# Two attentions of an eight-image chain in one block, with the work of the first one's end and the second one's start interleaved

### What is the reference?

```python
t = t + _L2_attn_ref(_ln_t(t), ...)   # 4 heads, SiLU of squared causal scores, position term, norm, gate
t = t + _L2_ffn_ref(_ln_t(t), ...)    # experts choose tokens:
    # probs = softmax over the 1024 tokens of x @ gate_w.T + gate_b, 16 experts
    # top 8 tokens of each expert, pooled = sum of value * token
    # out = W2 . gelu(W1 . pooled), scattered back to the 8 tokens, weighted
t = t + _L3_attn_ref(_ln_t(t), ...)   # 4 heads, softmax over all 1024 keys
t = t + _L3_ffn_ref(_ln_t(t), ...)    # 8 experts, top 2 of each token
```

### What was edited?

Both attentions become classes whose engine programs are generators that yield after every step, and one block runs them: the first attention's stages up to 7, then its stages 8 and 9 (48 steps, the drain) interleaved with the 16 steps of window -1, then windows 0 to 8. Window -2 and stage 10 are gone. The first choice is made one stage earlier. Image 0 of the second attention is prepared in stage 8 ("ahead"), with VectorE and ScalarE; POOL does images 1 on, image 1 and 2's layer norm and image 1's splitting among the drain's steps. The second choice's logits are taken in windows -1 and 0, its picks in window 0 and its outputs in window 1; its copies out of PSUM go to ScalarE, its arithmetic to POOL. The second attention's large buffers and its PSUM banks are now views of the first one's. Extra TensorE products whose results are not read stand in stage 8 and behind the first block's statistics.

```diff
-        UNREAD = (7, 5, 9)
+        UNREAD = (7, 5, 16)
-B_FIRST, B_LAST = -2, B + 2
+B_FIRST, B_LAST = -2, B + 1
-UNREAD_AT = {(B_FIRST, 0): 14, (B_FIRST, 14): 6, (B_FIRST + 1, 10): 18}
+UNREAD_AT = {(B_FIRST, 0): 14, (B_FIRST, 14): 6, (B_FIRST + 1, 10): 18, (B, 16): 10, (B, 22): 16}
-CHOOSING = {"first": B - 1, "second": B, "third": B + 1}
+CHOOSING = {"first": B - 2, "second": B - 1, "third": B, "ahead": B}
-FIRST, LAST = -2, B
+FIRST, LAST = -1, B
-CHOICE_MISC = {FIRST + 1: {1: ("cP",), 4: ("cQ",), 6: ("cD",), 8: ("cH",)},
-               FIRST + 2: {1: ("cO",), 5: ("cU",), 8: ("cS0",), 12: ("cS1",)}}
+CHOICE_MISC = {FIRST: {14: ("cG",)},
+               0: {0: ("cL0",), 1: ("cL1",), 9: ("cP",), 11: ("cQ",), 14: ("cD",), 15: ("cH",)},
+               1: {1: ("cO",), 3: ("cU",), 5: ("cS0",), 7: ("cS1",)}}
+PICKS = {11: range(0, 2), 12: range(2, 3), 13: range(3, 4), 14: range(4, 5)}
...
 # ScalarE, first attention
-                    if "second" in st.on and n == LAG:
+                    if "second" in st.on and n == 2:
                         act.preload_act_table(ACT.Exp)
                         choice.exponential(act, 0)
+                        act.preload_act_table(ACT.Silu)
+                    if "third" in st.on and n == LAG:
                         act.preload_act_table(ACT.Gelu)
+                        act.wait_ge(m_read, Stage(B - 1).read("cH"))
+                        choice.activate(act, 0, choice.hid[:, :, :].rearrange("p e b -> p (e b)"))
+                        act.preload_act_table(ACT.Exp)
...
 # POOL, window -1
+            def opening(silu_steps):
+                win = Window(FIRST)
+                pool.wait_ge(kept.cleared, 9)
+                advance(silu_steps, 10)
+                clear()
+                advance(silu_steps, 14)
+                next_norm(1, (ahead.taken, 1))
+                next_norm(2, (s_used, win.s_done("xlT")))
+                advance(silu_steps, 6)
+                split_first(win)
+                advance(silu_steps, 18)
+                split_second(win)
+                shift_parts(0, 0, 0)
+                pool.wait_ge(s_used, win.s_done("cG"))
+                choice.bias_logits(pool)
...
 # VectorE, windows
-                    if win.w == FIRST and m in (1, 3):
-                        take_logits(m // 2)
-                    if win.w == FIRST and m == 19:
-                        choice.pick(dve, 1, range(5))
+                    if win.w == 0 and m in PICKS:
+                        choice.pick(dve, 1, PICKS[m])
...
+                    if win.w == 0 and m == 5:
+                        dve.wait_ge(s_used, win.s_done("cL1"))
                         choice.find_peak(dve)
...
+DRAIN = {4: 24, 5: 25, 6: 26, 7: 28, 8: 29, 9: 31, 10: 32, 11: 33, 12: 47, 13: 48}
+        def through(silu_body, soft_body):
+            full_stages(silu_body)
+            drain, opening, done = drain_steps(silu_body), soft_body(Window(FIRST)), 0
+            for a in range(GROUPS):
+                until = DRAIN.get(a, done)
+                advance(drain, until - done)
+                done = until
+                advance(opening, 1)
+            for _ in drain:
+                pass
+            full_windows(soft_body)
```

More of the change, by code:

```diff
@@ L552, in norm_place @@
 def norm_place(st):
[L553 to L559, removed]
+    return NORM_PLACE["early" if "past early" in st.on else "late" if "prev" in st.on else "last"]
 class SiluConstants:
@@ L926, in activate, with __init__, sem @@
         act.activation(self.hid[:, :, :].rearrange("p e b -> p (e b)"), at[:, 0:NE * G], ACT.Gelu).then_inc(self.hid_made, 1)
-def silu_attention_layer(nc, t, kept, tokens, later, choice):
-    with ExitStack() as ctx:
+class Preparation:
+    def __init__(self, nc, ctx):
+        def sem(name):
+            return ctx.enter_context(nc.semaphore("e_" + name))
+        self.ln_step, self.ln_square, self.ln_var, self.xl_made = (
+            sem("ln_step"), sem("ln_square"), sem("ln_var"), sem("xl_made"))
+        self.split_step, self.rest_made, self.spread_made, self.v_made = (
+            sem("split_step"), sem("rest_made"), sem("spread_made"), sem("v_made"))
+        self.ones_made, self.turned, self.taken = sem("ones_made"), sem("turned"), sem("taken")
+Q_SIDE, K_SIDE = 0, 1
+SHIFT = 6
+FROM_HIGH = ((1, Q_SIDE), (4, Q_SIDE), (2, K_SIDE), (5, K_SIDE))
+FROM_MIDDLE = ((2, Q_SIDE), (1, K_SIDE))
+class SiluAttention:
+    def __init__(self, nc, ctx, t, kept, tokens, later, choice, ahead):
         def sb(name, shape, dt=F32):
@@ L1050, in body, with gpsimd @@
                             turned, 16)
-            over_stages(body)
-        @block.gpsimd
-        def _(pool):
+                if "ahead" in st.on:
+                    sp.wait_ge(ahead.ones_made, 2)
+                    sp.wait_ge(ahead.split_step, 4)
+                    sp.wait_ge(ahead.spread_made, 7)
+                    for side in (1, 0):
+                        sp.dma_start_transpose(qkT[:, 0, side, :, :, :].rearrange("p j g t -> p (j g) t"),
+                                               parts[:, side, :, :, :, :].rearrange("p j h s d -> p (j h s d)")).then_inc(
+                            ahead.turned, 16)
+            return body
+        def gpsimd(pool):
             pool.memset(v_pad[:, :, :, :, :], 0.0).then_inc(cleared, 1)
@@ L1106, in body @@
                         select(p, 23)
+                    if "second" in st.on and n == 9:
+                        ones_ahead()
+                    if "ahead" in st.on:
+                        if n == 14:
+                            square_ahead()
+                        if n == 15:
+                            normalise_ahead()
+                        if n == 20:
+                            spread_ahead()
                     if "own" in st.on and n - 1 in SELECTED:
@@ L1162, in weigh, with take_ahead, repeat_ahead @@
                                    scale=1.0 / D).then_inc(weighed, 2)
+                def take_ahead(a):
+                    act.wait_ge(m_made, st.made(f"s{a}"))
+                    act.activation(qkv_ahead[:, :, 4 * a:4 * a + 4, :].rearrange("p k r c -> p r k c"),
+                                   p_m[st.bank(f"s{a}")][:, 0:4 * 3 * C].rearrange("p (r k c) -> p r k c", k=3, c=C),
+                                   ACT.Copy).then_inc(ahead.taken, 1)
+                def repeat_ahead(slots, source, ready):
+                    act.wait_ge(ahead.split_step, ready)
+                    for s, side in slots:
+                        act.activation(parts[:, side, :, :, s, :], parts[:, side, :, :, source, :], ACT.Copy).then_inc(
+                            ahead.spread_made, 1)
                 def silu_qkv(a):
@@ L1318, in project_out, with turn_ahead, project_ahead @@
                     ins.then_inc(m_made, 1)
+                def turn_ahead():
+                    arrived(ahead.xl_made, 1)
+                    at = seat("sX")
+                    for a in range(2):
+                        ins = pe.transpose(at[:, a * P:(a + 1) * P],
+                                           xl[:, 4 * a:4 * a + 4, :].rearrange("p j c -> p (j c)"), ident[:, :])
+                    ins.then_inc(m_made, 1)
+                def project_ahead(a):
+                    if a == 0:
+                        pe.wait_ge(later.const_in, later.N_CONST)
+                        pe.wait_ge(later.bias_step, BiasStaging.STEPS)
+                        arrived(ahead.taken, 1)
+                    at = seat(f"s{a}")
+                    lo, n = later.BIAS["qkv"]
+                    pe.matmul(at[:, 0:n], later.ones[:, :], later.bias[:, lo:lo + n], start=True, stop=False,
+                              skip_group_check=True)
+                    pe.matmul(at[:, 0:n], xlT_ahead[:, a, :], later.w_in[:, :, :].rearrange("p r f -> p (r f)"),
+                              start=False, stop=True, skip_group_check=True).then_inc(m_made, 1)
                 def choose(name):
@@ L1507, in choose @@
                             choice.pool_own(dve, 0)
-                        if n == 23:
+                        if n == 20:
                             take("cD")
[L1510 to L1519, removed]
@@ new lines, in drained @@
+                def drained(n):
+                    if n == 3:
+                        copy_o(0)
+                    if n == 8:
+                        copy_cat(0)
+                        copy_o(1)
+                    if n == 9:
+                        take("cO")
+                    if n == 10:
+                        copy_cat(1)
+                    if n == 11:
+                        take("cU")
+                        dve.wait_ge(m_read, st.read("o1"))
+                        wait(dve, normed_made, p)
+                        dve.tensor_reduce(total2[:, :], cat[:, st.place("prev", 3), :, :], X, ALU.add).then_inc(ln2_step, 1)
+                    if n == 12:
+                        take("cS0")
+                    if n == 13:
+                        take("cS1")
```

(127 more changed lines are left out.)

561 lines of the change are left out of this document (311 added, 250 removed).

### What did one profiled run look like?

The page is one execution under the profiler, slowest core; times in us unless marked ns, Lnnn a source line. Parts: engine busy times, 40 slices in busy tenths (PEclk is TensorE's granted clock), DMA queues, the critical chain, the costliest instruction groups (busy, mean ns, idle before and its releaser), DMA issues.

```text
span 907.8 us, 19413 instructions; the slowest of 8 cores (897.5 to 907.8 us)
## 1 busy us (share of the span) xinstructions
PE 728.3 (80%) x5451; PEld 290.5 (32%) x5451; DVE 653.4 (72%) x1217; ACT 577.6 (64%) x934; POOL 463.6 (51%) x680
## 2 busy tenths in 40 slices
PE   1379668698898898757388999999999999999863
PEld 1343233244344344226141333232222222222211
DVE  6455364886787774663568899999999999999313
ACT  1223218888888987950111778887878887877851
POOL 8330346867778776741634242556474745423231
PEclk9999787898999999975555999999999999999995
DMA  8700144221220220000113030303021313111100
GB/s 267 207 3 10 49 80 80 53 32 23 54 52 3 47 48 1 2 1 1 25 23 58 14 59 13 60 18 58 16 52 20 59 20 59 13 20 13 18 7 7
DMA packets 111415, 37.26 MB, mean 41 GB/s; under 512 B 105985, under 2 KB 108306, under 8 KB 111314
## 3 DMA queue, kind: packets, MB, share of 16 engines
q1 hardware_dynamic: 110720, 35.97, 19.5%
q10 hardware_dynamic: 594, 0.05, 0.0%
HBM read 12.94 MB, written 2.10 MB: 17 GB/s over the span
## 4 chain that ended last, share of the span: by engine, by line
PE 35%; DVE 8%; issue 4%; ACT 2%; POOL 1%; DMA 1%; DVEq 0%; SPq 0%; ACTq 0%; POOLq 0%
PE d_p_o L2229 11%; PE d_p_k L2251 8%; PE d_p_s L2214 7%; DVE d_peaks L2390 6%; PE d_p_s L2323 2%; PE d_p_s L2198 2%; PE d_p_s L2293 1%; PE d_p_k L2278 1%; PE d_p_s L2284 1%; ACT d_wt L2111 1%; DMA d_qkT<-d_parts 1%; POOL d_rstd L2018 1%; PE d_p_s L2301 0%; PE d_p_s L2311 0%; PE d_p_k L829 0%
## 5 line engine op out<-in xcount | busy, mean ns | idle before, releaser
L2390 DVE TENSOR_REDUCE d_peaks<-d_p_k 128x1 f32<-128x512 f32 x512 | 321.9, 683 | 28.2 <-PE d_p_k L2251 26.2
L2111 ACT ACTIVATE d_wt<-d_p_s 128x512 f32<-128x512 f32 x512 | 274.0, 605 | 66.8 <-PE d_p_s L2214 64.0
L2251 PE MATMUL d_p_k<-d_qkT 64*128 64x512 bf16 x512 | 171.5, 398 | 15.7 <-DVE d_peaks L2390 11.9
L2214 PE MATMUL d_p_s<-d_qkT 64*128 64x512 bf16 x512 | 152.6, 381 | 1.5 <-ACT d_wt L2111 0.5
L1161 ACT ACTIVATE b_wt<-b_sq 128x2048 f32<-128x2048 f32 (+3 forms) x96 | 140.2, 1488 | 2.7 <-PE b_p_o L1243 2.3
L2229 PE MATMUL d_p_o<-d_wt,d_v_pad 128*32 128x512 f32 x1024 | 136.2, 604 | 0.9 <-ACT d_wt L2111 0.8
L1067 POOL TENSOR_TENSOR b_sq<-b_sq 128x1024 f32<-128x1024 f32 (+1 forms) x64 | 110.0, 1739 | 36.6 <-DVE b_sq L1401 36.6
L1145 ACT ACTIVATE b_sq<-b_p_s 128x1024 f32<-128x1024 f32 (+2 forms) x128 | 93.5, 762 | 41.9 <-PE b_p_s L1230 40.4
L1230 PE MATMUL b_p_s<-b_qkT 64*128 64x512 bf16 (+3 forms) x384 | 64.8, 344 | 36.5 <-DVE b_sq L1401 30.0
L1243 PE MATMUL b_p_o<-b_wt,b_v_pad 128*32 128x512 f32 (+3 forms) x768 | 87.2, 529 | 0.5 <-ACT b_wt L1161 0.4
L2251 PEld LDWEIGHTS d_p_k<-d_qkT 64*128 64x128 bf16 x512 | 41.2, 94 | 142.2 <-issue 135.9
(11 more groups left out here) (320 smaller groups left out, 1078.1 us busy)
## 6 DMA issues: line engine op xcount, KB each, us to landing
a_w<-in_L_conv_W SPq DMA_DIRECT2D x16, 512.0 KB, 13.2
a_xt<-in_x SPq DMA_DIRECT2D x4, 256.0 KB, 5.2
t<-a_rows SPq DMA_DIRECT2D x4, 256.0 KB, 2.3
b_x_in<-t SPq DMA_DIRECT2D x8, 128.0 KB, 3.5
out<-d_result SPq DMA_DIRECT2D x8, 128.0 KB, 2.3
bc_hankel<-in_pos_ext SPq DMA_DIRECT2D x1, 512.0 KB, 12.5
d_qkT<-d_parts SPq DMA_TRANSPOSE x32, 4.5
bias_whole<-in_b_late SPq DMA_DIRECT2D x1, 456.0 KB, 3.6
```

Source lines behind the costliest of these rows:

```text
L2111: act.activation(wt[:, (EXPS * o + n) % RING, :], tile(n)[:, :], ACT.Exp, scale=SCALE).then_inc(s_used, 1)
L2214: pe.matmul(seat(n)[:, :].rearrange("p (j t) -> p j t", t=P), qkT[rows, win.slot("own"), 1, kb, h // 2, :], qkT[rows, win.slot("own"), 0, ...
L2251: pe.matmul(free_bank((m, r))[:, :].rearrange("p (j t) -> p j t", t=P), qkT[rows, slot, 0, j, g, :], qkT[rows, slot, 1, half * J // 2:(hal ...
L2390: dve.tensor_reduce(peaks[:, n, r:r + 1], bank((m, r))[:, :], X, ALU.max).then_inc(k_used, 1)
```

### How long did it take before?

| | |
|---|---|
| time, median of 3 runs | 906.98 us (904.34 to 907.98) |
| the profiled execution, its own time | 909.3 us |
| its span, slowest of 8 cores | 907.8 us (others from 897.5) |
| busy: TensorE, VectorE, ScalarE, POOL | 728.3, 653.4, 577.6, 463.6 us |

### Faster or slower?

New time over old: 0.9851, so faster.

The changed kernel takes 893.39 us (median of 4, 891.49 to 896.74) against 907.17 for the kernel before in the same runs: 0.9851 of it, 95% interval 0.9830 to 0.9872, so 13.8 us faster. The profiled execution took 896.74 us, its slowest core (core 1) 895.2.

The account below looks back on a forecast made before the run. It took a chain of small steps, with no engine full, to bound the stretch changed, and VectorE to set the pace behind it. Sum: 907 - 18 - 3 + 4 = 890 us, range 878 to 901.

Parts of the forecast that it names:

- 18 us sooner: Second attention's first exponential at 476 us against 494.39, with image 0 started behind the first choice instead of the block's end.
- the last weights end about 3 us later: Last full image of the first attention: ScalarE gains an exponential and table loads of 1.28 us, so its end slips.
- no engine is full where the change acts: Between the first attention's last weights and the second's first exponential: ScalarE mostly waits, a chain of small steps.
- 12 to the token addition, 25 from there: Last weights to first peak: second token addition at 410 us, first peak near 435, against 432.91 and 457.71 before.
- 4 us added for the drain's steps: First peak to first exponential: 36.7 us before, some 4 more for drain steps among the peaks.
- the way to 912 us: POOL's single order holds VectorE in drained steps, second choice stalls two windows: 21 us lost and 5 more; slower 0.06.
- 3 saved on image 1's transpose: Window start: ScalarE's 2.57 us wait for image 1's transpose, held up by POOL's layer norm, goes: 3 us gained.
- 4 lost to the second choice's passes: Full window: second choice's peak and picks, five passes of about 1.2 us, less about 2 us of VectorE copies.
- slice 17: First of the profile page's slices 17 to 21, in the stretch before the second attention, read as granted clock 0.5.
- the row that had VectorE set the pace: Behind the stretch between the attentions: VectorE busy 35.12 of 40 us sets the pace, with TensorE beside it.

### Why was the prediction right in its sum and wrong in its parts?

The forecast was 890 us (878 to 901) and the measured time 893.4. The change puts the end of the first attention (the drain: finishing images 6 and 7) and the start of the second in one block. The main cause of the gain is that the second attention's preparation and row-maximum passes (peaks) now run in the waits of the drain: 15.8 us by experiment. The prediction had this mechanism, but mis-sized several terms in opposite directions and left one out, so part of its closeness is luck.

**What makes the kernel faster: overlap.** The prediction said that preparing image 0 beside the drain of images 6 and 7 would bring the first exponential 18 us sooner, from 494 to 476 us. It came at 473.6 (each on its kernel's slowest core). That this is overlap, and not the earlier first choice, the single block or the new split of work, is shown: with image 0 prepared one stage later and the whole drain ahead of the first peak, and the rest of the change in place, the kernel took 909.1 us, 1.0017 of the kernel before (0.9995 to 1.0038). With only the drain put ahead of the peaks it took 899.3. So overlap is worth 15.8 us, 10 from the early preparation and 6 from the interleaving of drain and peaks. The rest of the change is not without effect: without overlap, last weights to first exponential still took 84.7 us instead of 99.3, but the longer last full image and the longer first two windows use that up.

**The mis-sized term: "the last weights end about 3 us later".** The first token choice was moved into the last full image, and that image grew by 13.5 us, from 31.9 to 45.4. The prediction counted what ScalarE gains (two table loads and an exponential) and put nothing for VectorE's picks (the passes that find each expert's eight tokens) and TensorE's pooling products. It said that no engine is full where the change acts; that holds for the gap between the last weights and the first exponential, but in this image ScalarE was busy for 30.19 of 31.9 us. Before and after, on core 1 (stretch, length, busy PE, PEld, DVE, ACT, POOL, granted clock, DMA share, GB/s):

```profile
355.90:387.80 31.90, 26.09 (x218) 10.71 (x220) 21.64 (x35) 30.19 (x31) 21.59 (x21) 0.95 0.00 1
```

```profile
357.80:403.90 46.10, 34.08 (x246) 15.73 (x248) 26.42 (x41) 34.60 (x35) 22.02 (x24) 0.78 0.00 1
```

TensorE writes the scores in 24 units, by turns into two banks of PSUM, and must wait until ScalarE or VectorE has read the bank that comes next; so an engine that turns aside to the choice stops the scores. When each unit is read tells the parts (medians of the cores, delay against the kernel before, counted from 0): 4.0 us at unit 3, behind the exponential; 8.7 at unit 12, behind the picks; 13.0 at unit 16, behind the pooling products; 13.4 at the last. The first was tested: without the exponential and its table loads the image took 40.9 us, 4.5 less, and the kernel 890.7 (0.9812 of before, 0.9791 to 0.9833). TensorE's three waits of over 1.2 us in the changed kernel's image, for ScalarE and twice for VectorE, and then what ScalarE did in the first:

```profile
366.51 0.40 PE L1390 MATMUL b_p_s<-b_qkT 64*128 64x256 bf16 x2 [4.55 <-ACT b_sq L1279]
...
374.61 0.61 PE L1390 MATMUL b_p_s<-b_qkT 64*128 64x512 bf16 x2 [3.29 <-DVE b_sq L1586]
...
385.96 3.65 PE L828 MATMUL b_p_m<-c_xl,c_pickedT 128*64 128x128 f32 x16 [1.27 <-DVE c_pickedT L866]
```

```profile
361.49 1.28 ACT L1327 ACT_TABLE_LOAD   x1
362.78 1.15 ACT L951 ACTIVATE bias_whole<-bias_whole,c_peak 64x1024 f32<-64x1024 f32 x1
...
364.04 1.28 ACT L1329 ACT_TABLE_LOAD   x1
365.34 1.02 ACT L1279 ACTIVATE b_sq<-b_p_s 128x1024 f32<-128x1024 f32 x1
```

The other two are hardly bought back by less work: with the picks cut to 64 of 1024 columns and the pooling to one of eight products, the image was only 1.5 us shorter and the kernel took 892.6 us. The first pick still sat out a POOL operation (1.92 us for 64 columns), and TensorE's granted clock was 0.50 behind the shorter products. The clock is the smaller part: among the cores of the kernel without the exponential, 6.9 us more at 0.50 in this image went with 1.0 us more time, and the changed kernel has 13.7 to 20.5 us at 0.50 there. How the rest divides between hand-overs and waits for POOL stays open; moving the steps elsewhere was not tried.

The Trainium skill, page "ScalarE: Activation LUTs", section "What ACT_TABLE_LOAD costs", states about 1283 ns for a load, which this trace has too (1.28 us), and a drain of about 1380 ns more; here the next activation begins 0.02 us behind the load (364.04 + 1.28 to 365.34), so the measurement, two loads for 2.56 us, decides.

**What made up for it.** From the last weights to the first peak the prediction had 37 us (12 to the token addition, 25 from there). It measured 33.9 (median of the cores). From first peak to first exponential it had 41, with 4 us added for the drain's steps; it measured 34.8, and 32.2 without those steps, so they cost 2.6. POOL's long program order, feared as the way to 912 us, did not hold the peaks: VectorE's longest wait for POOL between the last weights and the first peak was 4.4 us, until 422.8 us, and the first cast of image 0 then still waited until 426.4 for ScalarE.

**The second choice in windows 0 and 1.** The prediction gave window 0 one us in all: 3 saved on image 1's transpose, 4 lost to the second choice's passes. The transpose's 2.57 us of waiting did go. But window 0 grew by 3.2 us and window 1, which it left out, by 2.8. On core 3 of each kernel, with windows 0 of 50.2 and 53.3 us, VectorE's busy time in window 0 rose from 42.3 to 47.1 us and TensorE's from 44.3 to 46.3. Window 1 took over the choice's outputs: 347 TensorE instructions instead of 298, and 2.3 us more of TensorE's time, with VectorE's the same. This was read from the traces, not isolated.

**Left out: unread products.** Seven more of them behind the first block's statistics, a line of the diff that the prediction did not price, are worth 2.6 us by themselves: put alone into the kernel before they gave 905.1 against 907.7 us (0.9963, 0.9944 to 0.9982). They are products whose results nothing reads. Taken out of the changed kernel, with the 26 in the drain, 5 us were lost (898.4), of which the stretches show only half.

The sum then, on the median core against the prediction's terms: the last image 10.5 us more than forecast, windows 0 and 1 together 5 more, the gap from last weights to first exponential 9 less, and the start 2.6 less. That leaves 4 us, and the time is 3.4 above the forecast. Two readings of the prediction's rows were loose, without a share in this: the granted clock is 0.7 in slice 17 and 0.5 only from 18 on, and in the row that had VectorE set the pace (35.12 of 40 us) TensorE is busier (36.93).

### What carries over to other kernels?

Work moved out of an idle stretch into a full one can cost more there than its own time on the busiest engine: with two buffers between producer and consumers, an engine that turns aside in program order holds up the others, and here ScalarE's 4 us were less than a third of the 13.5. Price such a move unit by unit, and look at what runs on POOL at that moment. The gain of this merge lay in starting the next phase's long chain of preparation in the waits of the last one's end; one tests that by starting that chain late and changing nothing else.

### What did the runs show of the hardware?

- A VectorE scaling from SBUF to SBUF waits out a POOL operation that has begun, and the wait shows as its own duration: 64x1024 took 0.74 us with POOL idle, 2.42 when it started 0.02 us behind a POOL multiplication of 1.89 us, and 64x64 took 1.92 in the same place. By the Trainium skill, page "SBUF — State Buffer", section "SBUF: two separate sides", VectorE (in a mode that uses two ports) and POOL share a pair of ports under an exclusive lock, held for the whole instruction. As an estimate by that rule, if the scaling runs in such a mode, it ends at POOL's end plus its own time: 370.89 + 1.89 + 0.74 = 373.52 against 373.33 measured, and 371.66 against 371.71 with 64 columns, counting nothing for its work; the traces agree. The reverse stands in the kernel before, where VectorE began 0.07 us ahead: POOL's small operation, 0.20 us in the changed kernel, took 0.73 and ended 0.05 us behind the scaling.

```profile
403.03 0.75 DVE L906 TENSOR_SCALAR bias_whole<-bias_whole,c_share 64x1024 f32<-64x1024 f32 x1
```

```profile
403.10 0.73 POOL L1093 TENSOR_SCALAR b_var<-b_squares 128x8 f32<-128x8 f32 x1 [4.56 <-DVE b_squares L1451]
```

- TensorE can run at half speed with a granted clock of 1.00 in the profile's rows: on core 3 of the kernel before, pairs of fp32 products of 512 columns took 2.04 us until 84.5 us and 1.02 behind it, and the window from 70 to 95 us shows 1.00 throughout. With seven more unread products ahead they took 1.02 from the first, and no record of these products was slow on any of the eight cores. So the durations of like products, not the clock column, told where the speed was lost.
- Leaving out TensorE work can leave the time nearly as it is. With one of eight pooling products kept in the last full image (0.66 instead of 3.65 us), the two groups of eight sums behind it took 1.94 us each at a granted clock of 0.50 on core 2; behind all eight products they took 1.68 and 1.07 us on the changed kernel's core 1. That the missing products are the reason for the low clock is not shown.
